# Linear attention: the chunk loop of a body of two chunks written out as eight chunks

### What does this kernel compute?

```python
xp = jnp.pad(x, ((0, 0), (2, 0), (0, 0)))
y = xp[:, 0:Tv] * w_dw[:, 0] + xp[:, 1:Tv + 1] * w_dw[:, 1] + xp[:, 2:Tv + 2] * w_dw[:, 2]
x = x + jnp.einsum('btd,ed->bte', y, w_pw)
qkv = jnp.einsum('btd,ed->bte', x, w_qkv).reshape(Bv, Tv, 3, H, Dh)
q, k, v = (qkv[:, :, 0], qkv[:, :, 1], qkv[:, :, 2])
q = _apply_rope(q, sin, cos)
k = _apply_rope(k, sin, cos)
q_phi = jax.nn.elu(q) + 1.0
k_phi = jax.nn.elu(k) + 1.0
kv_prefix = jnp.cumsum(k_phi[..., :, None] * v[..., None, :], axis=1)
k_prefix = jnp.cumsum(k_phi, axis=1)
num = jnp.einsum('bthd,bthdm->bthm', q_phi, kv_prefix)
denom = jnp.sum(q_phi * k_prefix, axis=-1, keepdims=True)
attn = jnp.einsum('btd,ed->bte', (num / (denom + 1e-06)).reshape(Bv, Tv, d), w_o)
delta = x - jnp.concatenate([x[:, :1], x[:, :-1]], axis=1)
x = x + jax.nn.sigmoid(jnp.einsum('btd,ed->bte', delta, w_gate) + b_gate) * attn
...
```

### What does the change do?

The helper `chunks` no longer sets up a loop on the engine that calls it: it calls `step` eight times with constant numbers, the first and the last with their flags as before, so that each engine's program holds every chunk. The seven stores of x2 are written out too. Operands, buffers, the order on each engine and the waits remain; counts in the waits and tile numbers that came from a loop register become constants.

```diff
-        def chunks(eng, step):
-
-            step(0, 0, True, False)
-            with eng.Fori(0, CHUNKS // 2 - 1) as pair:
-                step(2 * pair + 1, 1, False, False)
-                step(2 * pair + 2, 0, False, False)
-            step(CHUNKS - 1, 1, False, True)
+        def chunks(step):
+
+            for i in range(CHUNKS):
+                step(i, i % 2, i == 0, i == CHUNKS - 1)
...
-            with sp.Fori(0, CHUNKS - 1) as i:
+            for i in range(CHUNKS - 1):
                 x2_out(i)
...
-            chunks(pool, step)
+            chunks(step)
...
-            chunks(pe, step)
+            chunks(step)
...
-            chunks(act, step)
+            chunks(step)
...
-            chunks(dve, step)
+            chunks(step)
```

### What did one profiled run look like?

The page is one execution under the profiler, slowest core; times in us unless marked ns, Lnnn a source line. Parts: engine busy times, 40 slices in busy tenths (PEclk is TensorE's granted clock), DMA queues, the critical chain, the costliest instruction groups (busy, mean ns, idle before and its releaser), DMA issues.

```text
span 2492.2 us, 35150 instructions
## 1 busy us (share of the span) xinstructions
PE 2363.4 (95%) x13326; PEld 1939.1 (78%) x13344; DVE 1661.3 (67%) x2662; ACT 1103.0 (44%) x1683; POOL 51.9 (2%) x29
## 2 busy tenths in 40 slices
PE   5999869898985999999999999999999999999999
PEld 3766668888874888888888888888888888777777
DVE  6666577777865756666657587666576666857764
ACT  3333343333325545453635464535354535445452
POOL 0000010010100000000000000000000000000000
PEclk8999979999996999999999999999999999999999
DMA  9776320000002111111111111111111111111211
GB/s 363 285 277 260 144 73 10 10 18 10 10 35 83 60 60 55 55 58 54 57 53 60 51 51 55 52 45 54 51 55 52 51 55 59 44 47 51 81 39 43
DMA packets 49252, 188.44 MB, mean 76 GB/s; under 512 B 7248, under 2 KB 7504, under 8 KB 45008
## 3 DMA queue, kind: packets, MB, share of 16 engines
q1 hardware_dynamic: 49104, 186.36, 21.1%
HBM read 177.95 MB, written 8.39 MB: 75 GB/s over the span
## 4 chain that ended last, share of the span: by engine, by line
PE 65%; DVE 3%; ACT 1%; issue 1%; DMA 0%; SPq 0%; ACTq 0%; DVEq 0%
PE ff_ps_down L83 11%; PE ff_ps_down L85 11%; PE ff_ps_down L84 11%; PE ff_ps_up L83 10%; PE ff_ps_up L85 10%; PE ff_ps_up L84 10%; PE ff_ps_lead L1287 1%; DVE ff_stats L1634 0%; PE ff_ps_lead L1279 0%; PE ff_ps_up L1307 0%; ACT ff_h_raw L1462 0%; PE ff_ps_up L1287 0%; DVE r_lo L1706 0%; DMA ff_stage<-x_scratch 0%; DVE x_res L1777 0%
## 5 line engine op out<-in xcount | busy, mean ns | idle before, releaser
L83 PE MATMUL ff_ps_up<-r_hi,ff_up_hi 128*128 128x512 f32 x1120 | 449.7, 402 | 14.7 <-ACT ff_stage L1503 13.0
L85 PE MATMUL ff_ps_up<-r_hi,ff_up_lo 128*128 128x512 f32 x1120 | 438.0, 391 | 0.0
L84 PE MATMUL ff_ps_up<-r_lo,ff_up_hi 128*128 128x512 f32 x1120 | 437.5, 391 | 0.0
L83 PE MATMUL ff_ps_down<-ff_down_hi,ff_hid_hi 128*128 128x512 f32 x864 | 339.9, 393 | 0.0
L85 PE MATMUL ff_ps_down<-ff_down_hi,ff_hid_lo 128*128 128x512 f32 x864 | 336.6, 390 | 0.0
L84 PE MATMUL ff_ps_down<-ff_down_lo,ff_hid_hi 128*128 128x512 f32 x864 | 336.2, 389 | 0.0
L1782 DVE SCALAR_TENSOR_TENSOR x_res<-ff_ps_down,ff_share,x_res 128x512 f32<-128x512 f32 x256 | 191.7, 749 | 187.1 <-PE ff_ps_down L85 184.6
L1763 DVE TENSOR_TENSOR ff_hid_lo<-ff_stage,ff_hid_hi 128x512 fp32r<-128x512 f32 x320 | 220.6, 689 | 138.3 <-ACT ff_stage L1523 136.1
L83 PEld LDWEIGHTS ff_ps_up<-r_hi,ff_up_hi 128*128 128x128 f32 x1120 | 211.7, 189 | 59.9 <-issue 12.4
L85 PEld LDWEIGHTS ff_ps_up<-r_hi,ff_up_lo 128*128 128x128 f32 x1120 | 211.0, 188 | 44.9
L84 PEld LDWEIGHTS ff_ps_up<-r_lo,ff_up_hi 128*128 128x128 f32 x1120 | 211.3, 189 | 42.5
(11 more groups left out here) (272 smaller groups left out, 4268.6 us busy)
## 6 DMA issues: line engine op xcount, KB each, us to landing
passing<-up_w SPq DMA_DIRECT2D x80, 512.0 KB, 3.6
passing<-down_w SPq DMA_DIRECT2D x80, 512.0 KB, 3.7
xa_ctxT<-ctxT SPq DMA_DIRECT2D x16, 2056.0 KB, 7.9
passing<-ctxN SPq DMA_DIRECT2D x8, 2048.0 KB, 13.0
xa_ctxN<-ctxN SPq DMA_DIRECT2D x8, 2048.0 KB, 13.0
passing<-attn_w SPq DMA_DIRECT2D x6, 1024.0 KB, 5.2
x_res<-x SPq DMA_DIRECT2D x4, 1024.0 KB, 12.0
xa_ctxR<-ctxR SPq DMA_DIRECT2D x64, 64.0 KB, 11.4
```

Source lines behind the costliest of these rows:

```text
L83: pe.matmul(out, w_hi, m_hi, start=first, stop=False, skip_group_check=resumed)
L84: pe.matmul(out, w_hi, m_lo, start=False, stop=False, skip_group_check=resumed)
L85: return pe.matmul(out, w_lo, m_hi, start=False, stop=last, skip_group_check=resumed)
```

### How long did it take before?

| | before |
|---|---|
| median of 3 runs | 2492.99 us (2491.72 to 2493.01) |
| profiled execution, its own time | 2494.09 us |
| its span in the trace | 2492.2 us |
| instructions in the trace | 35150 |
| TensorE busy | 2363.4 us (95%) |
| VectorE busy | 1661.3 us (67%) |
| ScalarE busy | 1103.0 us (44%) |
| GpSimd busy | 51.9 us (2%) |
| mean granted TensorE clock | 0.977 |
| instruction queues (q8 and q14) | 148 packets, 2.08 MB |

### What did the forecast say?

One chain alternating between TensorE, ScalarE and VectorE bounds each chunk, so TensorE's holds between chunks count. Jumps 6.2 + 8.5 us and a sixth-chunk dip of at most 1.5 us make 16 us; 15.5 taken: 2493.0 - 15.5 = 2477.5 us, range 2474 to 2482.

### Faster or slower?

Change in run time: -0.28%.

| | before | after |
|---|---|---|
| median | 2492.42 us (6 runs, 2491.00 to 2497.82) | 2484.63 us (6 runs, 2482.31 to 2486.91) |
| ratio | | 0.9972, 95% interval 0.9961 to 0.9982 |
| profiled execution, its own time | 2494.09 us | 2482.31 us |
| its span in the trace | 2492.2 us | 2480.0 us |
| instructions in the trace | 35150 | 34886 |

Written out, the kernel is 7.8 us faster by the medians. In the two profiles the gain inside linear attention is 10.3 us, what follows it is unchanged, and what lies ahead of the first copy of q was 1.9 us shorter.

The account below looks back on a forecast made before the run.

Parts of the forecast that it names:

- what TensorE lost at its two jumps back: Between chunks at both jumps back: surplus of 6.2 and 8.5 us, about 1.3 us of it a late clock dip, goes.
- the rival: Six middle chunks, each fetched once, each lose some 6.5 us as at a jump: 2516 us; slower given 0.02.
- the first step: Late clock dips, fourth chunk (about 1.3 us) and sixth (at most 1.5 us), may come from the jumps; without them 13.4 us.
- the second step: Across the chunks of the loop: the change does the same arithmetic in the same order and takes both jumps away.
- the first pass of the loop: Loop's first pass, code also first met, shows no TensorE wait for issue; cited against a 6.5 us loss per straight chunk.

### Why was the prediction right in its direction and wrong in its size?

The prediction was 2477.5 us (2474 to 2482); the kernel took 2484.63 us, 7.8 us less than before where 15.5 us were forecast.

**Right: what TensorE lost at its two jumps back was the cost, and it goes in full.** The main cause of the measured gain is that the wait for instructions after each of TensorE's two jumps, and the slow clock behind it, are gone. Across the jumps the copies of q were 54.68 and 56.96 us apart, within a loop body 48.48 us; less a dip of 1.3 us that lay elsewhere that is 6.2 + 7.2 = 13.4 us. Written out, no distance between those copies is above 50.1 us and TensorE waits for issue nowhere in the stage; the rival that each straight chunk might lose 6.5 us, for 2516 us, did not come. With TensorE alone written out, and loops on all others, the distance across the first jump was 48.53 us and the kernel took 2482.19 us (0.9958 of before): the jumps of VectorE, ScalarE, GpSimd and the store queue were off the path.

**Wrong, the first step: that the dips of the clock go with the jumps.** The prediction found 13.4 us for the jumps and took 15.5 us, so it counted 2.1 us (of at most 2.8) for two dips of the clock in the scores of chunks, away from the jumps, though it left open that they might come from waits within a chunk. They need no jump: written out, the clock fell to a mean of 0.84 in the scores of three chunks instead of two, which cost 3.8 us against 2.5 us before, so the term was 1.3 us of loss and not 2.1 us of gain. TensorE waits 2.0 us ahead of the scores there and then does small products of 32 columns. With 14 idle products put into that wait in every chunk the clock stayed at 1.00 from the second chunk on, the stage took 375.41 in place of 379.25 us, and the median fell by 4.4 us, to 2481.34 us. But the wait is not the whole cause: the kernel with loops whose loop body was only moved has the same unfilled wait, and its clock fell in none of these chunks. With VectorE alone left in its loop the dips sat in two other chunks. Why the clock falls in some chunks and not in others with the same work stays open.

**Wrong, the second step: "the same arithmetic in the same order" at the same pace.** An exchange of masked scores between VectorE and TensorE takes 1.53 us in straight code and 1.46 us in the loop, three times a chunk, and a chunk 48.74 in place of 48.48 us: over the six chunks that were in the loop 1.5 us, a loss that the sum did not have. With VectorE alone left in its loop it is 1.46 us again and a chunk 48.53 us. The profile of before held this: its last chunk, always straight code, was 0.25 us longer from q to numerators than those in the loop (27.67 against 27.42 us). The prediction took the first pass of the loop, whose code is also met for the first time and which shows no wait for issue, as a measure of straight code; for TensorE's supply of instructions it was one, for VectorE's pace not.

**The sum for the stage**, then: 13.4 us for the jumps, less 1.5 us for VectorE's exchanges, less 3.8 - 2.5 = 1.3 us for the dips, less 0.35 us for one longer exchange in the seventh chunk: 10.3 us, what the profiles show from the first copy of q to the last copy of the numerators (389.43 - 379.09 us). Forecast were 15.5 us.

**A third step was tacit: that the medians move by what one profile shows of the stage.** Of the 7.7 us missing, the stage explains 15.5 - 10.3 = 5.2 us. The other 2.5 us, by which the medians moved less than the stage of the two profiles, stay open. The profile of before was a slow execution of its kernel and that of after a fast one (1.7 us above and 2.3 us below their medians), but 1.9 us of what parts the two lie ahead of the first copy of q. A second profile of the written-out kernel shows the same stage within 0.2 us (379.25 us), in a run of 2482.51 us where the median of 11 is 2485.73 us, only 5.6 us under that of the kernel before on the same chip (2491.29 us). Where the other executions lose 3 us more can't be seen, as only their spans and mean clocks are known; the part ahead of the first copy of q and the part behind the last numerators differ by up to 4.4 and 4.1 us between the profiles of the kernels tried.

**What the prediction did not ask: what a jump has to cost.** It took the price of 6.2 to 7.2 us as that of a jump. It is not. With the loop kept and its body merely moved within TensorE's program, by 14 products in the first chunk, a jump cost 1.87 and 1.67 us, one wait for issue of at most 1.6 us instead of two, with the clock at 1.00; that kernel took 2485.01 us, 0.9966 of before (0.9953 to 0.9979), as good as the whole change within the intervals. So of the 13.4 us, 3.5 us are two jumps and the rest, some 9.8 us, comes from where their target lay: nine products behind it the supply broke off a second time, for 1.6 and 2.3 us, and after both waits the clock was down for some 5 to 6 us. The Trainium skill, in "Runtime: NRT & Kernel Launch", section "Instruction fetch mechanics", says that instructions come in blocks of 16 KiB, 256 of them, fetched ahead in sequence alone, and that a taken branch to a target outside the blocks held waits for its fetch. The traces agree with the wait at the target (1.5 to 1.7 us), and the profile of before with the size: its queue q8 moved 1.74 MB of instructions in 106 packets, 16.4 KB each. A second wait that vanished when the body moved fits such blocks; that a border between two of them lay nine products behind the target is argued and not shown.

### What carries over to other kernels?

Where a loop on the bounding engine shows waits for issue, count them at each jump: here one was the jump, and a second a few products behind it went when the loop body was moved, which gave back as much as writing the loop out. Write out only the engine whose waits lie on the path; here TensorE alone took 2482.19 us and all engines 2485.73 us on the same chip (0.9958 and 0.9976 of before, with intervals that overlap slightly). Their stages differ by 3.0 us, 1.3 us of it VectorE's straight code, which answered TensorE 0.07 us later at each exchange, and 1.3 us one dip of the clock fewer. And book a gain of the clock apart from the gain of the wait in front of it: two dips away from the jumps had become three when the loop was written out, and with 14 products in a wait of 2 us there were none, for 3.8 us of the stage and 4.4 us of the median.

### What did the runs show of the hardware beyond expectation?

- A jump back on TensorE cost 1.7 to 1.9 us when its clock held, and 6.2 to 7.2 us when a second wait for issue of 1.6 and 2.3 us came nine products behind the target and the granted clock then fell to 0.50.
- Straight code brought in no more than the loop: the instruction queues moved 1.65 + 0.36 MB after and 1.74 + 0.34 MB before.
- With the same program on TensorE, the clock fell in the third, fifth and eighth chunk when VectorE's program was written out and in the fourth and seventh when VectorE kept its loop, where an undisturbed chunk was 0.2 us shorter.
- The written-out kernel with its wait filled had 0.8 us between its five runs, the unfilled one 5.5 us between eleven. The filled kernel with loops was not steadier (5.5 us, five runs), nor was the one with its body moved (5.3 us, eight runs), though the clock was at 1.00 from the second chunk on in both profiles; what varies there is open.
